# Value weights in memory of their own, preparation mixed with the first group

## What was changed

`w_v`, a tensor of its own, takes the value weights; its memory is that of `wo_hi` and `wo_lo`, which are written later. The preparation of each engine is cut into small functions, and these are called from `first`, where some are mixed with the calls of the first group. Image-row products are written to other banks. The listings of `first` and `last` have a new order; `body` is as before. The core of the diff:

```diff
+        w_v = setup.enter_context(nc.sbuf_tensor("w_v", [P, KE, C], F32))
         setup.close()
         wo_hi, wo_lo = (sb(n, [P, KC, C], F32R) for n in ("wo_hi", "wo_lo"))
...
-            sp.wait_ge(s["wqhi_done"], 1)
-            sp.wait_ge(s["wqlo_done"], 1)
-            sp.dma_start(w_tmp2[:, :, :], Wv).then_inc(s["wv_loaded"], 16)
...
+            def value_weights():
+                sp.dma_start(w_v[:, :, :], Wv).then_inc(s["wv_loaded"], 16)
...
-            sp.wait_ge(s["vT_done"], KC)
-            sp.wait_ge(s["qhi_done"], KC)
-            sp.wait_ge(s["qlo_done"], KC)
-            for c in range(KC):
+            def first_queries(c):
+                sp.wait_ge(s["wqlo_done"], 1)
+                sp.wait_ge(s["qhi_done"], c + 1)
+                sp.wait_ge(s["qlo_done"], c + 1)
                 load_queries(c)
...
             def first(n):
+                first_input()
+                inputs()
+                query_weights()
+                constants()
+                image_key_weights()
+                value_weights()
+                second_input()
+                image_value_weights()
+                first_queries(0)
+                first_queries(1)
+                first_queries(2)
+                key_stacks(0)
+                key_stacks(1)
+                first_queries(3)
+                first_queries(4)
+                first_maxima()
+                next_input(n)
+                output_weights()
                 queries(n, 0)
...
-            for n, v in (("kstack_loaded", 16 * 3 * B), ("v_copied", B), ("ones_done", 1), ("vblk_done", 2 * B),
-                         ("pool_link", KEYS)):
-                pe.wait_ge(s[n], v)
+            def stacks_ready():
+                for n, v in (("kstack_loaded", 16 * 3 * B), ("v_copied", B), ("ones_done", 1)):
+                    pe.wait_ge(s[n], v)
+
+            def rows_ready():
+                for n, v in (("vblk_done", 2 * B), ("pool_link", KEYS)):
+                    pe.wait_ge(s[n], v)
...
             def first(n):
+                text_gram(1)
+                text_gram(0)
+                keys(0)
+                turn_image()
+                keys(1)
+                image_keys()
+                image_dots(0)
+                first_query(0)
+                turn_image_keys()
+                first_query(1)
+                first_query(2)
+                value_chunk(0)
+                first_scores(0, 0)
+                image_dots(1)
+                first_query(3)
+                first_query(4)
+                value_chunk(1)
+                first_scores(0, 1)
+                first_scores(1, 0)
...
+                value_chunk(4)
+                first_maxima()
+                turn_values(0)
+                turn_values(1)
+                image_rows(0)
                 project(n, 0)
+                stacks_ready()
                 st(n, 0)
                 st(n, 1)
+                image_rows(1)
                 score(n, 0, 0)
+                project(n, 1)
                 st(n, 2)
+                gram(n, 0)
+                score(n, 0, 1)
+                st(n, 3)
+                project(n, 2)
+                rows_ready()
                 values(n, 0)
...
             def last(n, o, q):
                 st(n, 0)
-                gram_before(n, PAIRS - 1)
                 values_before(n, KC - 1)
                 st(n, 1)
+                gram_before(n, PAIRS - 1)
                 output(n, 2)
+                gram(n, 0)
+                sums_before(n, KC - 1)
+                values(n, 0)
                 st(n, 2)
```

More of the change, by code:

```diff
@@ L261, in _, with inputs @@
-            sp.wait_ge(s["khi_done"], 1)
-            sp.wait_ge(s["klo_done"], 1)
-            for b in range(B):
+            def inputs():
+                sp.dma_start(ctx_sb, ctxT).then_inc(s["ctx_loaded"], 16)
+                sp.dma_start(ip_rows, ctx_ip).then_inc(s["ctx_loaded"], 16)
+                sp.dma_start(w_tmp[:, 0:KE // 2, :], Wk[:, 0:KE // 2, :]).then_inc(s["wk0_loaded"], 16)
+                sp.dma_start(w_tmp[:, KE // 2:KE, :], Wk[:, KE // 2:KE, :]).then_inc(s["wk1_loaded"], 16)
@@ L405, in three, with text_gram @@
                 return nc.tensor.matmul(out, w_hi, v_hi, start=False, stop=stop)
-            pe.wait_ge(s["ctx_loaded"], 32)
-            for b in range(B):
+            def text_gram(b):
+                pe.wait_ge(s["ctx_loaded"], 32)
                 text = ctx_sb[:, :, b * T:(b + 1) * T]
@@ L413, in _, with keys, turn_image, image_dots @@
                                      start=(k == 0), stop=(k == KE - 1))
[L415 to L431, removed]
+            def keys(half):
+                pe.wait_ge(s["ctx_loaded"], 32)
+                pe.wait_ge(s[("wk0_loaded", "wk1_loaded")[half]], 16)
+                for k in range(half * KE // 2, (half + 1) * KE // 2):
+                    for c in range(KC):
+                        mm = nc.tensor.matmul(bank[c][:, 0:B * CTX], w_tmp[:, k, c * P:(c + 1) * P], ctx_sb[:, k, :],
+                                              start=(k == 0), stop=(k == KE - 1))
+                        if k == KE - 1:
+                            mm.then_inc(s["kT_done"], 1)
+            def turn_image():
+                pe.wait_ge(s["pool_link"], IDENT)
+                pe.wait_ge(s["ipn_ready"], 1)
+                for k in range(KE):
+                    mm = nc.tensor.transpose(bank[7][:, k * B * NIP:(k + 1) * B * NIP], ip_rows[:, k * P:(k + 1) * P],
+                                             ident[0:B * NIP, 0:B * NIP])
+                mm.then_inc(s["ipnT_done"], 1)
+            def image_dots(b):
+                pe.wait_ge(s["ipnT_copied"], 1)
                 for k in range(KE):
@@ L446, in ip_project, with image_keys, turn_image_keys @@
                 mm.then_inc(s[done], 1)
[L449 to L457, removed]
+            def image_keys():
+                pe.wait_ge(s["wkip_loaded"], 16)
+                pe.wait_ge(s["kT_copied"], 2)
+                ip_project(w_tmp3, "kip_done")
+            def turn_image_keys():
+                pe.wait_ge(s["ipnT_copied"], 1)
+                pe.wait_ge(s["pool_link"], CONSTS)
+                pe.wait_ge(s["kip_copied"], 2)
+                for c in range(KC):
+                    mm = nc.tensor.matmul(bank[7][:, c * B * NIP:(c + 1) * B * NIP], ip_proj[:, c * P:(c + 1) * P],
+                                          strip_sel[:, :], start=True, stop=True)
+                mm.then_inc(s["kipT_done"], 1)
             def q_chunk(h, c, bank_no=0):
@@ L594, in out_chunk, with first_query @@
                 mm.then_inc(s["y_done"], 1)
-            pe.wait_ge(s["wqhi_done"], 1)
-            pe.wait_ge(s["wqlo_done"], 1)
-            for c in range(KC):
+            def first_query(c):
+                if c == 0:
+                    pe.wait_ge(s["wqhi_done"], 1)
+                    pe.wait_ge(s["wqlo_done"], 1)
+                    pe.wait_ge(s["kip_copied"], 2)
                 if c >= 2:
@@ L602, in _, with value_chunk, first_scores, image_values @@
                 q_chunk(0, c, c % 2)
[L604 to L612, removed]
+            def value_chunk(c):
+                for n, v in ((("wv_loaded", 16), ("kT_copied", KC)), (("gram_ready", 2 * B),), (),
+                             (("kT_ready", 1),), (("vT_copied", 1),))[c]:
+                    pe.wait_ge(s[n], v)
+                for k in range(KE):
+                    mm = nc.tensor.matmul(bank[4 + c % 4][:, 0:B * T], w_v[:, k, c * P:(c + 1) * P],
                                           ctx_sb[:, k, 0:B * T], start=(k == 0), stop=(k == KE - 1))
-                if c < KC:
-                    mm.then_inc(s["vT_done"], 1)
-                if c == 2:
+                mm.then_inc(s["vT_done"], 1)
+            def first_scores(c, t):
+                n = c * TT + t
+                if n == 0:
                     pe.wait_ge(s["kblk_done"], 2)
[L618 to L629, removed]
+                    pe.wait_ge(s["kT_copied"], KC)
+                if n >= 2:
+                    pe.wait_ge(s["s_read"], n - 1)
+                scores(0, 0, c, t, n % 2)
+            def image_values():
+                pe.wait_ge(s["wvip_loaded"], 16)
+                pe.wait_ge(s["qlo_done"], KC)
+                ip_project(w_tmp3, "vip_done")
+            def turn_values(b):
+                pe.wait_ge(s["vT_copied"], KC)
                 for c in range(KC):
@@ new lines, in first @@
+                value_chunk(1)
+                first_scores(0, 1)
+                first_scores(1, 0)
+                value_chunk(2)
+                first_scores(1, 1)
+                first_scores(2, 0)
+                first_scores(2, 1)
+                image_values()
+                first_scores(3, 0)
+                first_scores(3, 1)
+                value_chunk(3)
+                first_scores(4, 0)
+                first_scores(4, 1)
+                value_chunk(4)
+                first_maxima()
@@ L777, in first @@
```

(258 more changed lines are left out.)

313 lines of the change are left out of this document (151 added, 162 removed).

## What the kernel has to compute

```python
q = heads(hidden_states @ W_q)
k_t, v_t = heads(text_ehs @ W_k), heads(text_ehs @ W_v)
probs_t = softmax(q @ k_t.T * attn_scale)
text_out = probs_t @ v_t
k_ip, v_ip = heads(ip_ehs @ W_k_ip), heads(ip_ehs @ W_v_ip)
sem = l2norm(probs_t @ text_ehs) @ l2norm(ip_ehs).T
probs_ip = softmax(q @ k_ip.T * attn_scale + 0.5 * sem) * spatial_mask
out = (text_out + probs_ip @ v_ip) @ W_out + b_out + residual
```

## Where the time went without the edit

| | |
|---|---|
| time, median of 3 runs | 750.43 us (747.71 to 752.72) |
| time of the profiled execution | 748.05 us |
| span of the profile | 746.1 us |
| TensorE matmul busy | 715.0 us, 96% |
| VectorE busy | 468.9 us, 63% |
| ScalarE busy | 332.1 us, 45% |
| GpSimd busy | 303.0 us, 41% |
| mean granted TensorE clock | 0.974 |
| share of the chain that ended last: TensorE | 88% |

### Its profile

How to read it: one execution, slowest core, us unless ns; L and a number is a source line. 1 busy time by engine, 2 the same in 40 slices (tenths; PEclk the granted TensorE clock), 3 DMA queues, 4 the chain that set the end, 5 groups by cost and what they waited for, 6 DMA issues and landing times.

```text
span 746.1 us, 18044 instructions
## 1 busy us (share of the span) xinstructions
PE 715.0 (96%) x5700; PEld 582.8 (78%) x5700; DVE 468.9 (63%) x1185; ACT 332.1 (45%) x859; POOL 303.0 (41%) x325
## 2 busy tenths in 40 slices
PE   7897989999999999999999999999999999998977
PEld 7794757788888888787888788887878887885657
DVE  3624367667676757576676757575767667576662
ACT  2323553635463544536354545345354545454501
POOL 7222343535352443525343534345253435344501
PEclk9897899999999999999999999999999999999997
DMA  9889325216171715234161717162442617171121
GB/s 364 335 141 177 99 52 121 67 38 150 35 170 36 171 42 137 76 96 118 50 144 43 160 36 173 42 160 53 110 104 55 144 36 163 28 176 37 59 63 43
DMA packets 75142, 80.31 MB, mean 108 GB/s; under 512 B 11352, under 2 KB 74072, under 8 KB 74208
## 3 DMA queue, kind: packets, MB, share of 16 engines
q1 hardware_dynamic: 75104, 79.82, 42.0%
HBM read 36.07 MB, written 10.49 MB: 62 GB/s over the span
## 4 chain that ended last, share of the span: by engine, by line
PE 88%; DVE 4%; DMA 3%; issue 3%; ACT 1%; POOL 1%; SPq 0%; POOLq 0%; DVEq 0%; ACTq 0%
PE bank L403 20%; PE bank L405 18%; PE bank L404 18%; PE bank L508 6%; PE bank L536 6%; PE bank L526 5%; PE bank L475 4%; PE bank L476 3%; PE bank L477 3%; DMA w_tmp<-Wk_ip_dram 3%; PE bank L567 2%; PE bank L612 1%; PE bank L444 1%; PE bank L494 1%; PE bank L544 0%
## 5 line engine op out<-in xcount | busy, mean ns | idle before, releaser
L1724 POOL TENSOR_TENSOR e_lo<-expT,e_hi 73x512 fp32r<-73x512 f32 x160 | 206.7, 1296 | 341.0 <-ACT e_hi L883 341.0
L1295 DVE TENSOR_TENSOR prod<-bank,expT 78x512 f32<-78x512 f32 x160 | 109.1, 682 | 65.3 <-PE bank L405 51.7
L929 ACT ACTIVATE expT<-bank 73x512 f32<-73x512 f32 x160 | 94.3, 589 | 108.4 <-PE bank L508 108.3
L403 PE MATMUL bank<-att_hi,wo_lo 128*128 128x256 f32 x400 | 117.9, 295 | 5.2 <-DVE y L1404 3.2
L403 PE MATMUL bank<-x_hi,wq_lo 128*128 128x256 f32 x400 | 114.8, 287 | 4.5 <-issue 4.0
L405 PE MATMUL bank<-x_hi,wq_hi 128*128 128x256 f32 x400 | 114.1, 285 | 0.0
L405 PE MATMUL bank<-att_hi,wo_hi 128*128 128x256 f32 x400 | 114.0, 285 | 0.0
L404 PE MATMUL bank<-att_lo,wo_hi 128*128 128x256 f32 x400 | 114.0, 285 | 0.0
L404 PE MATMUL bank<-x_lo,wq_hi 128*128 128x256 f32 x400 | 114.0, 285 | 0.0
L883 ACT ACTIVATE e_hi<-expT 73x512 fp32r<-73x512 f32 x160 | 100.3, 627 | 23.4 <-PE bank L405 23.2
L1283 DVE TENSOR_REDUCE rowmax<-bank 128x4 f32<-128x292 f32 x160 | 73.0, 457 | 31.2 <-PE bank L477 29.6
(11 more groups left out here) (141 smaller groups left out, 1363.6 us busy)
## 6 DMA issues: line engine op xcount, KB each, us to landing
stack<-q_hi SPq DMA_DIRECT2D x160, 128.0 KB, 3.7
x_in<-xT_dram SPq DMA_DIRECT2D x17, 640.0 KB, 5.6
stack<-q_lo SPq DMA_DIRECT2D x80, 128.0 KB, 3.7
y<-xT_dram SPq DMA_DIRECT2D x80, 128.0 KB, 4.3
yT_dram<-y SPq DMA_DIRECT2D x80, 128.0 KB, 1.7
w_tmp<-Wk_dram SPq DMA_DIRECT2D x2, 1280.0 KB, 8.5
w_tmp<-Wk_ip_dram SPq DMA_DIRECT2D x1, 2560.0 KB, 20.3
w_tmp<-Wv_dram SPq DMA_DIRECT2D x1, 2560.0 KB, 8.7
```

Of the source, the lines that this page charges most:

```text
L403: nc.tensor.matmul(out, w_lo, v_hi, start=start, stop=False)
L929: act.activation(expT[0:T, p % RING, :, :], st_ps[0:T, :].rearrange("p (a s) -> p a s", a=2), ACT.Exp, scale=SCALE).then_inc(s["exp_done"], 1)
L1295: dve.tensor_tensor(prod[:, p % 2, :, :], gram_ps[0:UROWS, :].rearrange("p (a s) -> p a s", a=2), expT[0:UROWS, p % RING, :, :], ALU.mult) ...
L1724: pool.tensor_tensor(e_lo[:, p % LBUF, :, :], expT[0:T, p % RING, :, :], e_hi[:, p % EBUF, :, :].bitcast(F32), ALU.subtract).then_inc(s["e ...
```

## Timing with the edit

The kernel now needs 1.4% less time.

The changed kernel takes 741.29 us as a median of 4 runs (734.52 to 743.71), the kernel before 751.58 us beside it (747.71 to 753.03). The ratio is 0.9858, with a 95% interval of 0.9826 to 0.9890: faster by 1.4%, some 10 us. In the profiled execution the span is 741.2 us, against 746.1.

What follows compares the result with a forecast made beforehand. The prediction took TensorE to set the pace over most of the span (96% busy), with the change acting in the first 90 us and last 60. Sum: 750.4 - 9 + 1 - 2 = about 740 us, range 732 to 747 us.

Steps and rivals of the forecast that it cites:

- The stop at the image rows and the clock behind it: End of the preparation: moving the wait behind two projections and four score pairs takes away 4 + 5 = 9 us.
- The value weights' own memory: End of the preparation: query stacks can be loaded as each chunk is ready, not after all value products; no separate price.
- New short waits, priced at 1 us: Listings of the first group: score chunks now follow closely on the splits they read, giving 1 us back.
- The first 24 us stay: Start of the kernel: bound by loading weights, in the same bytes, so no change.
- The last group, 2 us: Last group: a new order of the same chain of norms, weights and images may win 2 us, not more.
- The slower end: New listing: operations needing late data stall in-order engines three or four times, the clock falls, 755 us; slower by over 1%: 0.05.

## Review

### Why the prediction was right, and where its terms were off

The kernel takes 741.3 us; 740 was predicted, with 732 to 747 as the range. That the sum came so close is luck in part, because two of its errors cancel: too much was expected of the first group, too little of the last.

The main cause is in two halves. With the old listings of the last group and everything else changed, the kernel takes 745.9 us (ratio 0.9930, interval 0.9904 to 0.9955); with the image rows ahead of the first projection again and everything else changed, it takes 744.7 us (ratio 0.9933, 0.9903 to 0.9963). The whole change gives 0.9858. So about half of the 10 us comes from the end of the preparation, where TensorE no longer stands still for 4 us, and about half from the new order of the last group, and the two add up.

- **The stop at the image rows and the clock behind it.** The prediction read 4.03 us of stop and some 12 us at half clock, 9 us together. (It put the wait behind two projections; in the new listing it stands behind three.) The mechanism was right: the first projection starts 6.35 us sooner (60.62 us for 66.97), the clock is 1.00 from 63 to 80 us, and the first exponential comes 7.8 us sooner, the tenth 9.1 us sooner (91.43 us for 100.52). With the products and the wait put back ahead, a stop of 4.12 us is back and the first exponential is at 69.81 us.
- **The value weights' own memory.** The prediction named it beside the moved wait and gave it no price. It is a condition. In the kernel before, with the image-row wait moved and nothing else, TensorE stops 4.18 us for the stack loads instead, the clock is 0.50 behind it, and the ratio is 0.9986 (0.9965 to 1.0007). With the memory and earlier loads of the stack chunks alone it stops 4.02 us as before, and the ratio is 1.0004 (0.9975 to 1.0034); there the last stack loads, which wait for the maxima, went out at 63.24 us and not at 63.60, so this run did not shorten the second chain. In the changed kernel they go out at 60.12 us, which takes the new listing too. With the value weights back in the shared memory of the changed kernel, and the stack loads behind the last value product as that needs, the stop is 12.03 us and the ratio 1.0009. Two chains ended together, and a stop that two chains hold is won by shortening both. The Trainium skill, "DMA: Bandwidth & Descriptors" (section "Anatomy of one DMA — SWDGE (gpsimd) path"), fits a transfer issued from GpSimd by about 2 us plus its bytes at 436 GB/s; carried over to one 128 KB load of the stack, this is an estimate of 2.3 us. These loads are issued from SyncE, in a row, and the trace of that last run does not agree with the estimate: the median from issue to landing was 4.6 us. Each issue held SyncE's queue for 0.60 us, so that fifteen of them and the two of the maxima took 11 us to send.
- **New short waits, priced at 1 us.** This is the first of the two mis-sized terms. The listing puts the split of the next input last in the first group, so the first projection of group 1 stops 2.05 us for it, and in the profiled execution the clock was 0.50 for 17 us behind that. The stretch from the tenth exponential to the first of group 2 grew from 46.0 to 53.0 us: 6.9 us given back in this execution. Most of it is the length of the fall: with the image rows ahead again the same stop of 2.05 us was followed by a fall of 4 us only, as in the kernel before behind its 1.29 us, and the stretch took 47.8 us. With the split one instruction sooner on two engines the stop shrank to 0.15 us, the clock was 1.00 in the one execution profiled, and that stretch was 45.1 us; the median was 739.7 us, too near 741.3 to tell apart. As far as all executions tell, the start is worth about 5 us (the ratio of 0.9930 above), where 8 were predicted.
- **The first 24 us stay.** This held: the image-key product, which waits for its weights, starts at 24.83 us, and at 24.09 us before. The input now loads first, so TensorE's first matmul comes at 7.55 us and not at 5.08. The 0.7 us at the image-key product cannot be put down to that: it started at 25.13 us in the run that moved only the wait for the image rows and left the loads as in the kernel before.
- **The last group, 2 us, "not more, as the chain itself is not shorter".** This is the second mis-sized term: it measured about 5 us (741.3 us, and 745.9 with the old listings of the last group). From the first exponential of the last group to the end, four traces with the old listings took 70.1 to 70.8 us and four with the new 64.4 to 67.4. The chain of norms, weights, images and outputs is indeed as long, 29.5 us from the start of the last norms to the end in the old order and 29.9 in the new. But it starts 3.4 us sooner (711.36 us for 714.80, in two executions that are level up to the last group), and the listings give the reason, which no run tests by itself: the output chunks that stood ahead of it now fill the wait for it. The prediction looked at the length of the chain and not at when it begins. Between those two executions that is the whole difference, though the clock was 0.89 and not 0.66 in the stretch from 720 to 735 us: more matmuls stand there in the new order, 114 for 71. Other executions gained more; with the image rows ahead again and the new order of the last group, the stretch behind the start of the last norms took 28.3 us. What the rest of the 5 us is made of is not shown. The clock goes the same way: from the first exponential of the last group on, its mean was 0.87 to 0.90 over the next 68 us in the four traces with the old listings, and 0.92 to 0.94 over the next 61 to 64 us in the four with the new.
- **The slower end,** 755 us by stalls that pull the clock down, did not come, but its mechanism did, behind the stop at 96 us. The trace of the kernel before agrees behind its stop of 4.03 us (0.50 from 67 us on). The stops of 2.05 us in the changed kernel and of 1.29 us in the kernel before are shorter than those of the example, and the clock was at 0.50 behind them too; behind one of 1.70 us it was not.

### What to carry to other kernels

Where an engine stops at one point, list every chain that ends near it, and price a change by the second latest: here two chains ended within a few us, and an edit aimed at either alone was worth 0.1% or nothing. Near the end of a kernel, look at when the last serial chain can begin, not only at how long it is; independent work belongs behind its first instruction. Work for the next step that is listed last, as the split of the next input is here, can become the next step's stop.

### What the runs showed of the hardware

How long the half clock behind a stop lasts differs from run to run. With the image rows put back, a stop of 4.12 us is followed by a window of 4 us at 0.61 and one of 10 us at 1.00:

```profile
66.00:70.00 4.00, 3.60 (x17) 3.38 (x17) 0.00 (x0) 0.19 (x1) 0.00 (x0) 0.61 0.52 221
70.00:80.00 10.00, 8.49 (x60) 6.57 (x61) 2.70 (x6) 4.92 (x12) 3.99 (x4) 1.00 0.17 42
```

In the kernel before nearly the same stop, 4.03 us, was followed by 0.50 and still 0.57 in the window from 75 to 80 us. And the same stop of 2.05 us was followed by 17 us at 0.50 in the changed kernel and by 4 us at 0.57 in the one with the rows put back. The four runs of the changed kernel had a mean clock of 0.977 to 0.993 and took 743.7 to 734.5 us, the lowest clock the longest time: the scatter of this kernel goes with its clock.

The same stops need not bring a fall at all. In the last group the changed kernel and the one with the image rows ahead again have the same two stops, of 2.36 us and of 2.0 us, ahead of 720 us. Behind them the clock fell in the first and stayed up in the second:

```profile
720.00:724.00 4.00, 4.00 (x23) 4.00 (x24) 1.33 (x3) 0.34 (x1) 0.00 (x0) 0.59 0.53 166
```

```profile
720.00:724.00 4.00, 4.00 (x36) 4.00 (x36) 2.50 (x6) 0.24 (x1) 0.00 (x0) 1.00 0.56 170
```

What decides whether the clock falls behind a stop of 1.3 to 2.4 us, and for how long, was not tried.
